# Attention's row maxima: a mask product on TensorE against a mask added on VectorE

## The edit

The mask product is gone. VectorE adds a mask to the scores and takes the maximum in one instruction, one for each head; the mask is a bf16 tile of 1024 columns, zero but for the last 128, read from the column at which the last one ends on the diagonal. The sum is written to a bf16 tile that nobody reads, two in turn. In combine, y_hi and y_lo lie side by side, hi is multiplied by both in one product of 512 columns, and VectorE adds the second half of PSUM to the output. The loops of projection, close, dispatch and combine are written out.

```diff
-    for j in range(per):
-        body(j, j, 0)
-    with eng.Fori(1, total // per - 1) as i:
-        for j in range(per):
-            body(per * i + j, j, i)
+    for u in range(total - per):
+        body(u, u % per, u // per)
...
-        maskb = sb("maskb", [P, P], BF16)
+        wide_mask = sb("wide_mask", [P, S], BF16)
+        masked_rows = [sb(f"masked_rows{i}", [P, S], BF16) for i in range(2)]
...
                     dve.wait_ge(row_ready[slot], ONE + use(q, gi) + 1)
-                    if len(heads) == 2:
-                        src, dst = row_ps[slot][:, :, 0:n], mx[:, heads[0]:heads[0] + 2, qt]
-                    else:
-                        src, dst = flat(row_ps[slot][:, :, :])[:, 0:n], mx[:, heads[0], qt:qt + 1]
-                    ins = dve.tensor_reduce(dst, src, AX.X, ALU.max)
+                    if not (isinstance(q, int) and q == 0 and gi < 2):
+                        dve.wait_ge(row_used[slot], ONE + use(q, gi))
+                    for i, h in enumerate(heads):
+                        src = row_ps[slot][:, i, 0:n] if len(heads) == 2 else flat(row_ps[slot][:, :, :])[:, 0:n]
+                        ins = dve.tensor_tensor_reduce(masked_rows[slot][:, i * HALF:i * HALF + n], src, wide_mask[:, S - n:S], 1.0, NEG, ALU.add, ALU.max,
+                                                       mx[:, h, qt:qt + 1])
...
-                    diagonal = k0 + width == (qt + 1) * P
                     ins = pe.matmul(dst, q_rows[g][0:SCORE_ROWS, h, qt * P:(qt + 1) * P], k_rows[g][0:SCORE_ROWS, h, k0:k0 + width],
                                     start=True, stop=True)
-                    if diagonal:
-                        ins = pe.matmul(row_ps[slot][:, bank, width - P:width], identb[:, :], maskb[:, :],
-                                        start=False, stop=True, skip_group_check=True)
...
-            body(0, False)
-            with eng.Fori(1, CHUNKS) as c:
-                body(c, True)
+            for c in range(CHUNKS):
+                body(c, c > 0)
...
-        y_hi = [sb(f"y_hi{i}", [P, CHUNKS, E], F32R) for i in range(2)]
-        y_lo = [sb(f"y_lo{i}", [P, CHUNKS, E], F32R) for i in range(2)]
+        y_both = [sb(f"y_both{i}", [P, CHUNKS, 2, E], F32R) for i in range(2)]
...
+                def add_low(b, t):
+
+                    if t < 0:
+                        if isinstance(b, int) and b == 0:
+                            return
+                        b, t = b - 1, t + MT
+                    n = MT * b + t
+                    dve.wait_ge(half_ready, ONE + n + 1)
+                    part = h[t // NT][:, t % NT, :]
+                    dve.scalar_tensor_tensor(out=part, in0=o_ps[t % 2][:, E:2 * E], scalar=inverse[:, t % NROW:t % NROW + 1], in1=part,
+                                             op0=ALU.mult, op1=ALU.add).then_inc(h_ready, 1)
...
-                        for p, q in ((hi, y_hi), (hi, y_lo), (lo, y_hi)):
-                            ins = pe.matmul(o_ps[t % 2][:, 0:E], p[s][:, c, :], q[k][:, at, :],
-                                            start=(at == 0 and p is hi and q is y_hi), stop=(at == CHUNKS - 1 and p is lo))
+                        pe.matmul(o_ps[t % 2][:, :], hi[s][:, c, :], y_both[k][:, at, :, :].rearrange("p i e -> p (i e)"),
+                                  start=(at == 0), stop=(at == CHUNKS - 1), skip_group_check=True)
+                        ins = pe.matmul(o_ps[t % 2][:, 0:E], lo[s][:, c, :], y_both[k][:, at, 0, :],
+                                        start=False, stop=(at == CHUNKS - 1), skip_group_check=True)
                     ins.then_inc(used, 1)
```

More of the change, by code:

```diff
@@ L585, in _ @@
             def _(pool):
-                pool.tensor_copy(maskb[:, :], mask[:, :]).then_inc(ones_ready, 1)
+                pool.memset(wide_mask[:, 0:S - P], 0.0).then_inc(ones_ready, 1)
+                pool.tensor_copy(wide_mask[:, S - P:S], mask[:, :]).then_inc(ones_ready, 1)
                 pool.memset(gate[:, :], 0.0).then_inc(gate_open, 1)
@@ L623, in evacuate @@
                     act.activation(o_sb[:, 1 - n, :], o_ps[:, :], ACT.Copy).then_inc(o_out, 1)
-                act.wait_ge(ones_ready, ONE + 2)
+                act.wait_ge(ones_ready, ONE + 3)
                 for g in range(1, NQUAD):
@@ L689, in _ @@
                 dve.memset(ones_rows(0), TWO_ONES).then_inc(ones_ready, 1)
+                dve.wait_ge(ones_ready, ONE + 3)
                 for gi in range(NG):
@@ L797, in _ @@
                 PACE = paced_rows()
-                pe.wait_ge(ones_ready, ONE + 2)
+                pe.wait_ge(ones_ready, ONE + 3)
                 for g in range(2):
@@ L1252, in body @@
                                            inverse[t % 2][:, :].unsqueeze(1).to_broadcast([P, B, P]), ALU.mult).then_inc(probs_ready, 1)
-                body(0, False)
-                with pool.Fori(1, CHUNKS) as c:
-                    body(c, True)
+                for c in range(CHUNKS):
+                    body(c, c > 0)
             @block.tensor
@@ L1363, in combine @@
         x1_ready, o_stored = sems("x1_ready", HALVES), sems("o_stored", HALVES)
-        h_ready = sem("h_ready")
+        half_ready, h_ready = sem("half_ready"), sem("h_ready")
         ve_ready, rstd_ready, hn_ready, out_ready = sem("ve_ready"), sem("rstd_ready"), sem("hn_ready"), sem("out_ready")
@@ L1369, in batches @@
         def batches(eng, body):
[L1371 to L1377, removed]
+            for b in range(B):
+                body(b, b % 2)
         place.start_sems()
@@ L1481, in quotient @@
                     act.activation(h[s][:, t % NT, :], o_ps[t % 2][:, 0:E], ACT.Copy, scale=inverse[:, t % NROW:t % NROW + 1]
-                                   ).then_inc(h_ready, 1)
+                                   ).then_inc(half_ready, 1)
                 act.wait_ge(neg_ready, ONE + 1)
@@ L1519, in split_y @@
                         dve.wait_ge(used, ONE + SIDES * MT * (b - 1))
-                    part = lambda a: a[k][:, g * GROUP:(g + 1) * GROUP, :]
-                    dve.tensor_copy(part(y_hi), y_raw[g % 2][:, :, :]).then_inc(y_hi_ready, 1)
+                    part = lambda i: y_both[k][:, g * GROUP:(g + 1) * GROUP, i, :]
+                    dve.tensor_copy(part(0), y_raw[g % 2][:, :, :]).then_inc(y_hi_ready, 1)
                     dve.wait_ge(y_hi_ready, ONE + r + 1)
-                    dve.tensor_tensor(part(y_lo), y_raw[g % 2][:, :, :], part(y_hi).bitcast(F32), ALU.subtract).then_inc(y_split, 1)
+                    dve.tensor_tensor(part(1), y_raw[g % 2][:, :, :], part(0).bitcast(F32), ALU.subtract).then_inc(y_split, 1)
+                def add_low(b, t):
[8 more added lines that the diff above has]
+                                             op0=ALU.mult, op1=ALU.add).then_inc(h_ready, 1)
                 def invert(b, t):
@@ L1565, in body @@
                             statistics(u, s)
+                        add_low(b, t - 1)
                         low(b, t, 1)
@@ L1571, in _ @@
                 batches(dve, body)
+                add_low(B - 1, MT - 1)
                 statistics(UNITS - 1, HALVES - 1)
```

## The program it belongs to

```python
x = x + _layernorm(attn(_layernorm(x)))
x = x + _layernorm(ffn(_layernorm(x)))

# attn
scores = jnp.einsum('bhqd,bhkd->bhqk', qh, kh) / scale
scores = jnp.where(causal, scores, -jnp.inf)
probs = jax.nn.softmax(scores, axis=-1)
attn = jnp.einsum('bhqk,bhkd->bhqd', probs, vh)
# ffn
logits = jnp.einsum('bmd,dnp->bmnp', x, phi)
dispatch = jax.nn.softmax(logits, axis=0)
combine = jax.nn.softmax(logits.reshape(bsz, m, n * p), axis=-1).reshape(bsz, m, n, p)
slots = jnp.einsum('bmd,bmnp->bnpd', x, dispatch)
y = jnp.einsum('bnpd,nde->bnpe', slots, W) + b[None, :, None, :]
out = jnp.einsum('bnpd,bmnp->bmd', y, combine)
```

## Baseline

| what | before |
|---|---|
| time, median of 3 runs | 3016.3 us (3013.48 to 3021.11) |
| profiled execution: time, span | 3018.85 us, 3017.1 us |
| busy: PE, PEld, DVE | 2786.3, 2073.9, 2188.4 us |
| busy: ACT, POOL | 1477.2, 747.9 us |
| row maxima, L653, DVE | x768, busy 710.2 us, idle before them 239.5 us |
| row products, L726, PE | x1536, busy 454.6 us |
| mask products, L729, PE | x1024, busy 224.2 us |
| combine's products, L1604, PE | 3 groups of x1024, busy 301.9, 291.6 and 291.0 us |
| mean granted TensorE clock | 0.962 of full speed |

### One profiled run, no edit

How to read it: one execution, slowest core, us unless ns; L and a number is a source line. 1 busy time by engine, 2 the same in 40 slices (tenths; PEclk the granted TensorE clock), 3 DMA queues, 4 the chain that set the end, 5 groups by cost and what they waited for, 6 DMA issues and landing times. The chain is left out here.

```text
span 3017.1 us, 55046 instructions
## 1 busy us (share of the span) xinstructions
PE 2786.3 (92%) x21056; PEld 2073.9 (69%) x21056; DVE 2188.4 (73%) x3071; ACT 1477.2 (49%) x2532; POOL 747.9 (25%) x849
## 2 busy tenths in 40 slices
PE   8969999999999999576899999999999976999998
PEld 4633333333333333154899999999999976999998
DVE  7967777777777777076788888888888854555554
ACT  4542767777777777445232222232222314565664
POOL 4540121221212121255232232332223310111011
PEclk9986999999999999888999999999999997999999
DMA  6775464545455452275344444443444435665663
GB/s 212 262 239 81 78 101 73 101 79 98 83 93 87 88 92 52 70 243 181 83 100 97 98 110 125 104 104 97 99 123 112 104 85 215 202 218 182 217 203 111
DMA packets 349664, 384.92 MB, mean 128 GB/s; under 512 B 18868, under 2 KB 299832, under 8 KB 339000
## 3 DMA queue, kind: packets, MB, share of 16 engines
q1 hardware_dynamic: 349496, 382.67, 49.5%
HBM read 221.91 MB, written 159.91 MB: 127 GB/s over the span
## 5 line engine op out<-in xcount | busy, mean ns | idle before, releaser
L653 DVE TENSOR_REDUCE att_mx<-att_row_ps 128x1 f32<-128x1024 f32 (+7 forms) x768 | 710.2, 955 | 239.5 <-PE att_row_ps L729 227.5
L615 ACT ACTIVATE att_probs<-att_col_ps 128x512 f32<-128x512 f32 (+3 forms) x1536 | 674.2, 492 | 319.0 <-PE att_col_ps L751 306.6
L726 PE MATMUL att_row_ps<-att_k,att_q 96*128 96x512 bf16 (+3 forms) x1536 | 454.6, 340 | 54.2 <-DMA att_k<-parts 25.1
L1264 PE MATMUL disp_ring<-moe_phi,moe_xfT 128*128 (+1 forms) x4096 | 483.5, 277 | 9.7 <-ACT disp_kept L1230 7.1
L1251 POOL TENSOR_TENSOR disp_probs<-disp_probs,disp_inverse 128x1024 f32<-128x1024 f32 x128 | 301.7, 2357 | 737.0 <-DVE disp_inverse L1187 737.0
L1277 PE MATMUL disp_slots_ps<-disp_probs,moe_xf 128*128 128x128 f32 x4096 | 478.3, 275 | 2.6 <-POOL disp_probs L1251 2.6
L1264 PEld LDWEIGHTS disp_ring<-moe_phi,moe_xfT 128*128 128x128 f32 x4096 | 472.5, 194 | 10.7 <-ACT disp_kept L1230 7.7
L1277 PEld LDWEIGHTS disp_slots_ps<-disp_probs,moe_xf 128*128 128x128 f32 x4096 | 469.9, 192 | 4.5 <-POOL disp_probs L1251 3.0
L1235 ACT ACTIVATE disp_probs<-disp_probs 128x1024 f32<-128x1024 f32 x128 | 135.4, 1058 | 689.2 <-DVE disp_probs L1171 689.2
L751 PE MATMUL att_col_ps<-att_q,att_k 99*128 99x512 bf16 (+3 forms) x1536 | 450.7, 332 | 18.4 <-ACT att_probs L615 18.3
L751 PEld LDWEIGHTS att_col_ps<-att_q,att_k 99*128 99x128 bf16 x1536 | 141.8, 97 | 332.9 <-issue 223.1
(11 more groups left out here) (115 smaller groups left out, 3612.3 us busy)
## 6 DMA issues: line engine op xcount, KB each, us to landing
logits<-disp_kept SPq DMA_DIRECT2D x128, 512.0 KB, 5.4
comb_rows<-logits SPq DMA_DIRECT2D x64, 1024.0 KB, 4.9
parts<-qkv_parts SPq DMA_DIRECT2D x64, 384.0 KB, 2.8
att_q<-parts SPq DMA_DIRECT2D x192, 128.0 KB, 5.1
att_k<-parts SPq DMA_DIRECT2D x192, 128.0 KB, 7.6
v_ones<-qkv_v_ones SPq DMA_DIRECT2D x16, 1024.0 KB, 5.5
att_v<-v_ones SPq DMA_DIRECT2D x32, 512.0 KB, 10.1
att_T<-att_o_sb SPq DMA_DIRECT2D x32, 512.0 KB, 3.1
```

The source lines that it names most:

```text
L615: ins = act.activation(probs[i][:, h, 0:width], col_ps[slot][:, 0:width], ACT.Exp, scale=float(HD) ** -0.5)
L653: ins = dve.tensor_reduce(dst, src, AX.X, ALU.max)
L726: ins = pe.matmul(dst, q_rows[g][0:SCORE_ROWS, h, qt * P:(qt + 1) * P], k_rows[g][0:SCORE_ROWS, h, k0:k0 + width], start=True, stop=True)
L1264: ins = pe.matmul(ring[slot][:, b, :], xfT[:, e, b * S + t * P:b * S + (t + 1) * P], phi_sb[:, e, bass.ds(c * P, P)], start=(e == 0), stop ...
```

## A guess before measuring

The prediction took TensorE to bound attention, with some stalls on VectorE, and combine. Gains of 28 us (attention), 13 (combine) and 2 (written-out loops) took 3016 to about 2974 us, range 2925 to 3035.

## Measured

New time over old: 0.9832, so faster.

The kernel after the change took 2966.8 us, median of 4 runs (2963.96 to 2969.1), against 3016.8 us before: a ratio of 0.9832 (95% interval 0.9816 to 0.9847), 50 us faster. The profiled execution has a span of 2967.4 us and a mean granted clock of 0.963 (before 0.962), so the mean clock explains none of it.

A forecast was written before the change was run, and what follows sets the result against it.

The forecast's parts named there:

- TensorE sets attention's pace and VectorE stalls it: Attention, 650 to 1050 us: TensorE busy 385 of 400 us, VectorE 304, two PSUM slots between; stage follows TensorE, some stalls.
- Removing 1024 mask products takes at most 61 us off TensorE: Attention, TensorE: each mask product delays its successor by 0.06 us, so dropping 1024 gains at most 61 us.
- the forecast's term for attention, 28 us: Attention: the net gain entered in the forecast's sum, 28 us.
- The fused instruction (mask added and maximum taken in one) streams at 1.04 ns an element: Attention, VectorE: fused instruction keeps the reduction's rate, one element per 1.04 ns; 256 more instructions add 40 us.
- 1024 small second instructions for the maximum: Attention, VectorE: a second small instruction expected for the accumulated maximum, 1024 of them.
- the 157 ns fixed part: VectorE: fixed time per instruction, taken from 1219 ns for 1024 elements and 688 ns for 512.
- Combine shortens by 13 us of a possible 20: Combine, bound by TensorE: a chunk falls from 0.36 to 0.34 us, times 1024 is 20 us; 13 us taken.
- The feared cost of the low half's addition on VectorE: Combine: the addition sits on the way to freeing PSUM, so 13 us were taken instead of 20.
- Written-out loops save 2 us: Loops written out: may save 2 us and cost some instruction loading.
- The other side, 3040 us, with VectorE as the pacemaker: Attention: accumulator reads cost VectorE 200 us more, stalls grow 40 us, kernel ends at 3040; slower by over 0.3%: 0.25.

## Looking back

### Why the prediction was right

It forecast 2974 us (2925 to 3035) and faster with 0.64; the kernel took 2966.8 us, against 3016.8 before. The main cause of these 50 us is that TensorE no longer makes the 1024 mask products: taking them out of the kernel before, with everything else kept, brought 37 us (2981.2 us against 3017.8 beside it). In the whole change attention gave 32 us of the 50 and combine 18. The direction was right, and so was the path through TensorE, but that the total came out within 8 us was in part luck: what TensorE gives up in attention and what VectorE takes on were both put too high and offset each other, and a third of combine's gain was not foreseen.

- *TensorE sets attention's pace and VectorE stalls it.* Right, and more so than was said. With VectorE reading only half of each row's scores the kernel took 2925.5 us, 61 us less than with attention's part of the change alone (2986.1 us). The scores go from TensorE to VectorE through two PSUM slots, and lightening either engine shortened the stage, VectorE by these 61 us and TensorE, with its mask products out and the old reduction kept, by 37 us.
- *Removing 1024 mask products takes at most 61 us off TensorE; of this the forecast's term for attention, 28 us, keeps about half.* The half came out, but not because VectorE's new load gives the rest back. Taking the products out with the old reduction kept brought 37 us, and with VectorE's columns halved 41 us by the times (2967.2 to 2925.5 us). A quad (four heads of one batch, 32 to a kernel) has 32 mask products of 0.058 us, 1.86 us. All of it went, but 0.60 us came back as longer steps at seven places, six of them where TensorE waits for VectorE to free a slot, and that with VectorE's load unchanged. So most of the loss, about 19 us, comes with the removal itself, and little of it from VectorE's new load.
- *The fused instruction (mask added and maximum taken in one) streams at 1.04 ns an element and adds 40 us for 256 more instructions to VectorE, and 1024 small second instructions for the maximum.* The rate is right: 1220 ns for 1024 columns and 686 for 512 leave 1.04 ns a column. What failed is the load: VectorE's busy time in attention grew from 744 to 764 us, 20 us for both, where the 256 instructions alone were put at 40. The second instruction does exist, an accumulator read, 1024 times at 83 ns, but it starts as the next fused instruction starts: two fused instructions of 896 columns with the read between them begin 1015 ns apart, two reductions 1007 ns. And the 157 ns fixed part was read from durations; 84 ns of it lie under the next instruction, so a pair of heads as two fused instructions costs some 80 ns more than as one reduction. Put on its own into the kernel before, with the mask products kept, the fused instruction made it 10 to 12 us slower (3029.9 us against 3017.8).
- *28 us from attention.* No run shows this term, an estimate of the author's. The runs showed 32 us in its place: 37 us from the removal, less about 5 us that the fused instruction costs on the path. With attention changed and nothing else the kernel took 2986.1 us, 32 us less than before.
- *Combine shortens by 13 us of a possible 20.* It shortened by 18 us, and by the same amount when only combine was changed (3001.7 us against 3020.4 beside it). But only 12 us of that are the products: a chunk fell from 0.36 to 0.345 us (0.34 was forecast, with 0.22 us for the 512-column product, which took 0.23), and the distance between half tiles (of 128) from 3.75 to 3.65 us. The other 6.7 us were one jump of combine's loop, for which TensorE stood 4.6 us and then ran at a granted clock of 0.51 for some 5 us. The feared cost of the low half's addition on VectorE did not come: the one wait of TensorE's output products for VectorE, 11.2 us, was there before and stayed.
- *Written-out loops save 2 us.* This was the author's estimate, and no row gives it. In projection and dispatch nothing of the kind is seen (1.2 us shorter, 0.1 us longer). In combine the loop did cost 6.7 us before, at that one jump of 6.3 us; with the shorter body the same jump took 0.2 us, and so combine gained its 18 us with its loops kept.
- *The other side, 3040 us, with VectorE as the pacemaker.* It needed an accumulator read at the full fixed part of 157 ns. The reads came 1024 times, but each added 8 or 9 ns to a step.

### What to carry to other kernels

Price an instruction by the distance between two starts in a dense stretch, not by its duration: on VectorE here 84 of the 157 ns that looked like a fixed part lay under the next instruction.

Do not count a step that is taken from the busiest engine as won in full when its neighbours take its output through a ring of few slots. Here TensorE was busy 96% of the time, VectorE 76% (650 to 1050 us), with two slots between them, and a step of 0.058 us brought 0.037 to 0.046 us, two thirds to four fifths. The rest came back where TensorE waits for a slot.

Look at the second engine for the larger lever. Halving VectorE's columns brought 61 us where removing all the mask products brought 37 us; halving as such leaves keys out of the maximum, so it shows what is to be had and not how.

And look at a loop's jumps in the trace. One of them took 6.3 us here and cost 6.7, more than a third of what the whole change of combine brought.

### What the runs showed of the hardware

A fused add-and-maximum on VectorE, PSUM f32 plus SBUF bf16, with a 1024-column bf16 result written to SBUF, takes 1220 ns, as long as a plain maximum over the same PSUM (1219 ns): neither the second operand nor the write shows in its length. The accumulator read behind it (83 ns) starts with the next instruction, both at 615.09 us in the timeline above. In a dense row the step from one fused instruction to the next is 8 or 9 ns longer than that of the reductions (1015 against 1007 ns for 896 columns, 749 against 740 for 640). One reduction over two heads of 256 columns (688 ns) against two fused instructions of 256 (421 ns each) looks like 154 ns more; by the steps it is 0.61 against 0.69 us, 0.08 us more.

A jump back of a loop on TensorE's queue took 6.2 to 6.4 us in six kernels whose body has 48 output products a tile, and 0.21 us in one with 32. While it lasted TensorE stood for 4.5 to 4.7 us. In the kernel before, the granted clock was 1.00 from 2755 to 2760 us and 0.51 from 2765 to 2770 us, where a product of 256 columns stepped on by 0.21 instead of 0.12 us; from 2770 us it was 1.00 again.
